# Neighbourhood attention: scores as two 16-bit products instead of three, with stacked keys and query copies spread tile-innermost

## The chip, the cores and the metric

The kernel runs on one core of one Trainium2 chip. Its time is the device time of one execution in microseconds (us). The kernel before took 3024.94 us (median of three runs, 3017.59 to 3025.9). The engines are named as in the profile: PE is the matrix engine (PEld its weight loads), DVE the vector engine, ACT the scalar engine, POOL the general-purpose engine, SP the engine that only issues DMA transfers here (SPq its queue).

## The reference, cut to what matters

The layer is a 7 x 7 neighbourhood attention over 8 images of 128 channels and 56 x 56 pixels, followed by a mixture of experts. The change touches only the attention scores, `q . k` for every pixel and head:

```
h, d = 16, 8
qkv = (layernorm_c(x) @ qkv_w.T);  q, k, v = qkv[0] * d**-0.5, qkv[1], qkv[2]
for a in range(7):
    ka = take(k, si + a, axis=rows)                 # si, sj: window starts, clipped at the border
    for c in range(7):
        kac = take(ka, sj + c, axis=cols)
        logits.append(einsum('bhijd,bhijd->bhij', q, kac) + bias_i[:, :, bj])
attn = softmax(stack(logits));  out = sum_t attn[..., t] * v_t;  y = out @ proj_w.T + proj_b
x = x + y
t = tokens(x);  t = t + top2_experts(layernorm_t(t), 8 experts of 128 -> 512 -> 128)
```

Everything is 32-bit. The kernel writes a 32-bit query or key as the sum of a 16-bit high part and a 16-bit low part, and multiplies the parts as 16-bit products (the profile counts one matmul instruction for each of these, and two for a 32-bit product).

## The kernel before, in words

**Tiles.** A tile is 4 x 4 = 16 pixels. Its keys are the 10 x 10 = 100 pixels round it. Eight heads of a tile (8 heads x 16 pixels = 128 columns) are one score matrix, 128 x 100; the other eight heads are a second one. A strip is one row of 14 tiles, a pair is two strips, and there are 7 pairs in an image and 56 in all. A unit is two neighbouring tiles with their 16 heads: 4 score matrices. There are 14 units in a pair, 784 in all.

**Scores** (`scores`, L495 to L512). The stationary operand of each product is a query tile spread over the 128 columns: partition 8h + e holds dimension e of head h and is zero in the columns of every other head. The moving operand is the 10 x 10 key window, read in place from `kimg`, which holds the image's keys as a bf16 high half and an fp16 low half, 128 partitions (16 heads x 8 dimensions) each. Three products add up in PSUM: high query with high key, high query with low key, low query with high key. Only 64 of the 128 partitions of each product carry the eight heads at hand. One unit has 12 such matmuls.

**Queries.** `a_q` on PE (L475) makes q for a pair. ACT copies it to `qring` as bf16 (`a_q`, L1017), DVE writes the remainder as fp16 (`a_q_l`, L656); high and low interleave as the two halves of a 32-bit word. SP then copies it to the spread tensor `qexp` (stored in `held`), one DMA for each of the 16 heads (`spread_q`, L331), each with 28 tiles of 16 words a partition. `qexp` is double-buffered by the parity of the pair.

**Keys.** `a_k` on PE (L479), ACT copies the high half straight into `kimg` (L1024), DVE writes the low half (L664).

**Rest of a unit.** DVE adds the bias and takes the row minimum (L678), ACT takes the exponential (L1061), PE transposes (L520), ACT evicts (L1069), PE multiplies by the values (`weigh`, L533), DVE normalises and picks each head's own columns (L690, L697, L708), POOL splits off a low half (L962), and PE folds the heads and projects once per strip (L546, L492).

**Order.** The order on each engine is written out by hand. `body(I, J, par)` handles the attention of pair J and, in between its 14 units, the layer norm and the q, k, v of pair I = J + 3 and the routing of pair J - 2. On PE unit m runs `scores(m)`, `transposes(m - 3)`, `weigh(m - 4)`; then, in units 1, 3, 8, 9, 10 and 12, the mean, variance, spread, q, k and v matmuls of pair I. All of these use one PSUM bank, so q, k and v follow each other through ACT and DVE. On DVE unit m runs the bias of m and the normalising of m - 5. SP's queue for a body is: store of the last pair's first strip, load of the next input, 12 window loads of values (`windows`, L343 and L346), `spread_q(J + 1)`, a store, a load, 12 more window loads, and the store of the values of pair I (`store_v`). The pairs run in a loop with 8 bodies unrolled.

After the last pair the experts run; the change does not touch them.

Of the kernel before, what the change touches and what calls it, by code (L numbers as in the profile page):

```python
# [33 lines left out]
TS = 4  # L34
# [20 lines left out]
LAG = 3  # L55
# [26 lines left out]
WIN_DMAS = 16 * (KW + 2)  # L82


def build(nc, x, qkv_w_t, rpb, proj_w_t, proj_b, w_router, w1, b1, w2, b2, cst, win, cst2, out):
# [9 lines left out]
    with ExitStack() as ctx:  # L95
# [47 lines left out]
        def asb(name, shape, dt=FP32):  # L143
# [5 lines left out]
        kimg_h, kimg_l = kimg[:, 0], kimg[:, 1].bitcast(FP16)  # L149
# [3 lines left out]
        qexp = held[:].rearrange("p (a s t h q) -> p a s t h q", a=2, s=2, t=NTILE, h=HEADS)  # L153
# [73 lines left out]
            var_done ve_done root_done spread_done xn_done q_done q_h q_out k_done k_h k_out v_done v_out v_store q_exp0 q_exp1  # L227
# [6 lines left out]
        with nc.Block() as block:  # L234
# [65 lines left out]
            def _(sp):  # L300
# [22 lines left out]
                def spread_q(J, par):  # L323

                    sp.wait_ge(s["q_out"], J + 1)
                    if isinstance(J, int) and J < 2:
                        sp.wait_ge(s["zeroed"], par + 1)
                    else:
                        sp.wait_ge(s["s_done"], UPP * (J - 1))
                    for h in range(HEADS):  # L330
                        sp.dma_start(qexp[h * HD:(h + 1) * HD, par, :, :, h, :].rearrange("p s t q -> p (s t) q"),  # L331
                                     qring[h * HD:(h + 1) * HD, bass.ds((J % QRING) * PAIR, PAIR)]
                                     .rearrange("p (t q) -> p t q", q=NQ)).then_inc(s[f"q_exp{par}"], 16)
# [33 lines left out]
                def body(I, J, par):  # L367
# [5 lines left out]
                    if J is None:  # L373
                        if fetch:
                            load_x(I + 1)
                        if I == 0:
                            spread_q(0, 0)
                        store_v(I)
                        if I == 1:
                            windows(0, 0, False)  # L380
                        return
# [17 lines left out]
                    if I is not None:  # L399
                        store_v(I)  # L400
# [30 lines left out]
            def _(pe):  # L431
# [63 lines left out]
                def scores(J, m, par):  # L495
                    st, u = divmod(m, UNITS)
                    if m == 0:
                        pe.wait_ge(s[f"q_exp{par}"], 16 * HEADS * (J // 2 + 1))
                    if m >= 2 or not (isinstance(J, int) and J == 0):
                        pe.wait_ge(s["max_done"], UPP * J + m - 1)  # L500
                    base = krow(J, st) * W
                    for t in range(2):
                        tile = 2 * u + t
                        k0 = min(max(TS * tile - 3, 0), W - KW)
                        k_h, k_l = (bass.AP(half.tensor, half.offset + base + k0, [list(half.ap[0]), [W, KW], [1, KW]])
                                    for half in (kimg_h, kimg_l))
                        for blk in range(2):
                            q_h, q_l = (half[:, par, st, tile, 8 * blk:8 * blk + 8, :].rearrange("p h q -> p (h q)")
                                        for half in (qexp_h, qexp_l))
                            for n, (a_, b_) in enumerate(((q_h, k_h), (q_h, k_l), (q_l, k_h))):  # L510
                                mm = pe.matmul(ps_s[m % 2][:, 2 * t + blk, :], a_, b_, start=n == 0, stop=n == 2)  # L511
                    mm.then_inc(s["s_done"], 1)  # L512
# [73 lines left out]
                def body(I, J, par):  # L586
                    if J is not None:
                        pe.wait_ge(s["k_out"], J + 2 if not isinstance(J, int) else min(J + 2, PAIRS))
# [31 lines left out]
            def _(v):  # L620
# [29 lines left out]
                def a_q_l(I):  # L650
                    v.wait_ge(s["q_h"], I + 1)
                    for st in range(2):
                        hi, lo = (bass.AP(half.tensor, half.offset + 2 * ((I % QRING) * PAIR + st * STRIP) + odd,
                                          [list(half.ap[0]), [2 * TS, TS], [2 * NQ, NTILE], [2, TS]])
# [6 lines left out]
                def a_k_l(I):  # L661
                    v.wait_ge(s["k_h"], I + 1)
                    at_ = bass.ds(within(I % NPAIR, 0, NPAIR - 1) * PAIR, PAIR)
                    v.tensor_tensor(kimg_l[:, at_], ps_a[:, 0:PAIR], kimg_h[:, at_], ALU.subtract).then_inc(s["k_out"], 1)  # L664
# [336 lines left out]
            def _(a):  # L1001
# [7 lines left out]
                def a_q(I, par):  # L1009
                    a.wait_ge(s["q_done"], I + 1)  # L1010

                    if not (isinstance(I, int) and I < QRING):
                        a.wait_ge(s[f"q_exp{(par + LAG) % 2}"], 16 * HEADS * ((I - (QRING - 2)) // 2))
                    for st in range(2):
                        dst = bass.AP(qring_h.tensor, qring_h.offset + 2 * ((I % QRING) * PAIR + st * STRIP) + 1,
                                      [list(qring_h.ap[0]), [2 * TS, TS], [2 * NQ, NTILE], [2, TS]])
                        i = a.activation(dst, ps_a[:, st * STRIP:(st + 1) * STRIP]  # L1017
                                         .rearrange("p (r t c) -> p r t c", r=TS, c=TS), ACT.Copy)
                    i.then_inc(s["q_h"], 1)

                def a_k(I):
                    a.wait_ge(s["k_done"], I + 1)
                    at = within(I % NPAIR, 0, NPAIR - 1) * PAIR
                    a.activation(kimg_h[:, bass.ds(at, PAIR)], ps_a[:, 0:PAIR], ACT.Copy).then_inc(s["k_h"], 1)  # L1024
# [461 lines left out]
```

## Time and profile before

| | us |
|---|---|
| median of three runs | 3024.94 |
| the profiled execution, its span | 3025.4 |
| of it, from the first score matmul to the end of attention | about 2135 |
| of it, experts | about 808 |

| engine | busy us over the span | share |
|---|---|---|
| PE | 2700.1 | 89% |
| PE weight loads | 2406.2 | 80% |
| DVE | 2264.9 | 75% |
| ACT | 2114.8 | 70% |
| POOL | 1583.0 | 52% |

The span is that of the program's first to last instruction and equals the time of the run. The shares are means over two stages with different limits; the attention stage has to be read for itself. In the prediction a body is the work between the first score matmuls of two successive pairs.

### The profile page before, as it was taken

The numbers are of one execution on the slowest core, as the hardware profiler recorded it, in microseconds if no ns is written. First come the engines' busy times: TensorE is split into PE (matmuls) and PEld (weight loads), VectorE is DVE, ScalarE is ACT, GpSimd is POOL, SyncE is SP. The second block draws the span as 40 slices with busy tenths as digits, with TensorE's granted clock in tenths as the row PEclk, the third lists the DMA queues.
The fourth block names the chain that finished last, engine by engine and source line by source line (L and its number), as shares of the span: only waits on it lengthen the run. The fifth ranks groups of instructions, "written<-read, shape, count | busy, mean of one in ns | idle before, by whom it ended". The sixth has DMA issues, their size and how long they took to land. (4 is left out here: it accounts for less than half of the span.)

```text
span 3025.4 us, 112172 instructions
## 1 busy us (share of the span) xinstructions
PE 2700.1 (89%) x31346; PEld 2406.2 (80%) x31451; DVE 2264.9 (75%) x12559; ACT 2114.8 (70%) x5724; POOL 1583.0 (52%) x2025
## 2 busy tenths in 40 slices
PE   4799999999999998999999999999957999999833
PEld 2789999899989998999899989999945766776622
DVE  2568888787878886888688878888876788888756
ACT  1468888788877886888688768888856777777600
POOL 2125555455545554555455545555574777777700
PEclk9799999999999999999999999999978999999955
DMA  2565566466546564556555555656556545444387
GB/s 48 134 129 120 128 124 124 106 132 123 125 100 127 125 128 100 125 124 125 110 123 124 126 116 123 123 123 126 135 101 127 117 117 117 114 115 118 89 270 243
DMA packets 714051, 378.55 MB, mean 125 GB/s; under 512 B 422528, under 2 KB 669984, under 8 KB 713504
## 3 DMA queue, kind: packets, MB, share of 16 engines
q1 hardware_dynamic: 660704, 235.97, 40.6%
q10 hardware_dynamic: 24192, 81.67, 9.3%
q0 software_dynamic: 28608, 54.48, 6.1%
q8 instruction: 237, 3.88, 0.6%
q14 instruction: 310, 2.54, 0.3%
HBM read 233.43 MB, written 98.11 MB: 110 GB/s over the span
## 5 line engine op out<-in xcount | busy, mean ns | idle before, releaser
L1061 ACT ACTIVATE pr<-sc,nmx 128x100 f32<-128x100 f32 x3136 | 923.8, 369 | 62.1 <-DVE nmx L678 61.1
L962 POOL TENSOR_TENSOR oml<-om 128x256 f16<-128x256 f32 x784 | 479.6, 612 | 920.7 <-DVE om L708 904.1
L533 PE MATMUL bank<-vwin,pt 100*128 100x65 f32 x6272 | 809.3, 273 | 36.8 <-DVE om L708 28.2
L678 DVE CUSTOM_DVE_ANT_0 sc<-bank,near 128x100 f32<-128x100 f32 x3136 | 633.6, 257 | 263.7 <-PE bank L511 221.6
L533 PEld LDWEIGHTS bank<-vwin,pt 100*128 100x128 f32 x6272 | 776.8, 195 | 55.0 <-ACT pt L1069 39.6
L511 PE MATMUL bank<-kimg,held 128*128 (+2 forms) x9408 | 631.8, 216 | 43.4 <-issue 26.1
L511 PEld LDWEIGHTS bank<-kimg,held 128*128 128x128 bf16 (+1 forms) x9408 | 565.0, 101 | 91.1 <-issue 60.0
L1069 ACT ACTIVATE pt<-bank 100x512 f32<-100x512 f32 x784 | 460.6, 587 | 235.2 <-PE bank L520 220.1
L1405 ACT ACTIVATE work<-bank,b_sb 128x512 f32<-128x512 f32 (+1 forms) x735 | 436.2, 699 | 169.0 <-PE bank L1281 169.0
L1387 POOL DMA_INDIRECT yrows<-ye,meta x420 | 448.5, 1068 | 156.9 <-issue 115.2
L930 POOL DMA_INDIRECT xrows<-rows,idx x448 | 433.9, 969 | 114.9 <-issue 75.5
L520 PE MATMUL bank<-cst_sb,pr 128*100 128x128 f32 x3136 | 479.6, 276 | 0.0
L708 DVE TENSOR_TENSOR om<-bank,orec 128x128 f32<-128x128 f32 x1568 | 383.0, 285 | 32.0
L1332 DVE TENSOR_TENSOR work<-work 128x512 bf16<-128x512 f32 x420 | 290.5, 692 | 103.4 <-ACT work L1405 93.9
L1281 PE MATMUL bank<-xT,held 128*128 128x512 bf16 x1156 | 268.6, 381 | 71.9 <-DMA xT<-xrows 42.9
L520 PEld LDWEIGHTS bank<-cst_sb,pr 128*100 128x100 f32 x3136 | 318.1, 130 | 0.3
L1295 PEld LDWEIGHTS bank<-held,work 128*128 128x128 bf16 x5040 | 290.1, 98 | 24.5
L1295 PE MATMUL bank<-held,work 128*128 x5040 | 298.4, 219 | 0.0
L1281 PEld LDWEIGHTS bank<-xT,held 128*128 x1260 | 115.6, 98 | 191.8 <-issue 67.7
L678 DVE DVE_READ_ACCUMULATOR2_ANT nmx<- 128x1 f32 x3136 | 259.2, 83 | 2.9
L697 DVE TENSOR_TENSOR orec<-bank,rec 128x32 f32<-128x32 f32 x784 | 150.0, 191 | 27.1
L1315 PE MATMUL bank<-cst_sb,ys 112*128 112x112 f32 x224 | 56.5, 407 | 100.8 <-DVE ys L1361 100.8
(132 smaller groups left out, 2999.5 us busy)
## 6 DMA issues: line engine op xcount, KB each, us to landing
vwin<-v_pix SPq DMA_DIRECT2D x1120, 60.5 KB
near<-bias_rows ACTq DMA_DIRECT2D x112, 600.0 KB, 4.7
work<-yrows SPq DMA_DIRECT2D x112, 224.0 KB, 3.9
held<-qring SPq DMA_DIRECT2D x896, 14.0 KB
v_pix<-vrow SPq DMA_DIRECT2D x56, 225.8 KB
xin<-in_x SPq DMA_DIRECT2D x56, 224.0 KB
xres<-in_x SPq DMA_DIRECT2D x112, 112.0 KB
x<-xres SPq DMA_DIRECT2D x112, 112.0 KB
```

What stands on the lines that cost most here:

```text
L511: mm = pe.matmul(ps_s[m % 2][:, 2 * t + blk, :], a_, b_, start=n == 0, stop=n == 2)
L520: mm = pe.transpose(ps_t[m % 2][0:NKEY, k * 128:(k + 1) * 128], pr[:, ring(m, par), k, :], ident)
L533: mm = pe.matmul(ps_av[m % 2][:, 2 * t + blk, :], pt[:, m % 2, 2 * t + blk, :], vwin[:, st, 2 * u + t, 64 * blk:64 * blk + 65], start=True ...
L678: i = v.tensor_tensor_reduce(out=sc[:, ring(m, par), k, :], in0=ps_s[m % 2][:, k, :], in1=near[:, st, ct, k, :], scale=-1.0, scalar=-MASKE ...
L930: g.indirect_dma_start(out=xrows, out_offset=bass.IndirectOffsetOnAxis(ap=idx[:, par, j, n:n + 1], axis=0), in_=rowsi[:, par, j, n, :], in ...
L962: g.tensor_tensor(oml[:, st, u], om[:, st, u], om_h[:, st, u], ALU.subtract).then_inc(s["oml_done"], 1)
L1061: i = a.activation(pr[:, r, k, :], sc[:, r, k, :], ACT.Exp, bias=nmx[:, r, k:k + 1], scale=-1.0)
L1069: i = a.activation(pt[:, m % 2].rearrange("p a q -> p (a q)"), ps_t[m % 2][0:NKEY, :], ACT.Copy)
L1281: mm = pe.matmul(ps_h[f][:, :], a_[:, w], xT[:, r % XR, part, :], start=n == 0, stop=n == 2)
L1295: mm = pe.matmul(o[:, g * C:(g + 1) * C], a_[:, slot, tok], b_[:, w], start=f == 0 and g == 0 and n == 0, stop=f == FC - 1 and g == 3 and ...
L1387: g.indirect_dma_start(out=yrows, out_offset=bass.IndirectOffsetOnAxis(ap=meta[:, r, q, 1:2].bitcast(U32), axis=0), in_=ye[:, r % XR, q, : ...
L1405: j = a.activation(h[:, slot], ps_h[f][:, :], ACT.Relu, bias=b1_sb[:, bass.ds(e * FC + f, 1)])
```

## The change

Queries are copied to both partition halves, and for each block of eight heads the key image holds 64 partitions of high halves and 64 of low halves. One product of the high query with this stack gives high x high + high x low, one of the low query gives low x high + low x low: two matmuls per score matrix instead of three. The DMAs that spread queries double (each head goes to both halves), and the tensor is laid out so that the tile index is innermost: each DMA writes one contiguous run of 448 words a partition, and a tile's 128 columns are 28 words (112 bytes) apart instead of one word (4 bytes). `qring` is laid out the same way, so that the pixels that ACT and DVE write next to each other are 28 words apart. The keys go through a small tensor `kt` and four more DMAs per pair (`stack_k`) into `kimg`.

```diff
+Q_DMAS = 16 * 2 * HEADS
...
-        kimg_h, kimg_l = kimg[:, 0], kimg[:, 1].bitcast(FP16)
+        kt = asb("kt", [C, 2, PAIR], BF16)
...
-        qexp = held[:].rearrange("p (a s t h q) -> p a s t h q", a=2, s=2, t=NTILE, h=HEADS)
+        qexp = held[:].rearrange("p (a b h q t) -> p a b h q t", a=2, b=2, h=HEADS // 2, q=NQ)
...
                     for h in range(HEADS):
-                        sp.dma_start(qexp[h * HD:(h + 1) * HD, par, :, :, h, :].rearrange("p s t q -> p (s t) q"),
-                                     qring[h * HD:(h + 1) * HD, bass.ds((J % QRING) * PAIR, PAIR)]
-                                     .rearrange("p (t q) -> p t q", q=NQ)).then_inc(s[f"q_exp{par}"], 16)
+                        blk, hb = divmod(h, HEADS // 2)
+                        for half in (0, 64):
+                            sp.dma_start(qexp[half + hb * HD:half + (hb + 1) * HD, par, blk, hb].rearrange("p q t -> p (q t)"),
+                                         qring[h * HD:(h + 1) * HD, bass.ds((J % QRING) * PAIR, PAIR)])\
+                                .then_inc(s[f"q_exp{par}"], 16)
+
+                def stack_k(I):
+
+                    sp.wait_ge(s["k_out"], I + 1)
+                    at_ = bass.ds(within(I % NPAIR, 0, NPAIR - 1) * PAIR, PAIR)
+                    for blk in range(2):
+                        for part in range(2):
+                            to = 64 * (blk ^ part)
+                            sp.dma_start(kimg[to:to + 64, blk, at_], kt[64 * blk:64 * blk + 64, part]).then_inc(s["k_in"], 16)
...
                     if I is not None:
+                        stack_k(I)
                         store_v(I)
...
-                        k_h, k_l = (bass.AP(half.tensor, half.offset + base + k0, [list(half.ap[0]), [W, KW], [1, KW]])
-                                    for half in (kimg_h, kimg_l))
                         for blk in range(2):
-                            q_h, q_l = (half[:, par, st, tile, 8 * blk:8 * blk + 8, :].rearrange("p h q -> p (h q)")
-                                        for half in (qexp_h, qexp_l))
-                            for n, (a_, b_) in enumerate(((q_h, k_h), (q_h, k_l), (q_l, k_h))):
-                                mm = pe.matmul(ps_s[m % 2][:, 2 * t + blk, :], a_, b_, start=n == 0, stop=n == 2)
+                            stack = kimg[:, blk]
+                            k_hl = bass.AP(stack.tensor, stack.offset + base + k0, [list(stack.ap[0]), [W, KW], [1, KW]])
+                            for n, half in enumerate((qexp_h, qexp_l)):
+                                mm = pe.matmul(ps_s[m % 2][:, 2 * t + blk, :],
+                                               half[:, par, blk, :, :, st * NTILE + tile].rearrange("p h q -> p (h q)"), k_hl,
+                                               start=n == 0, stop=n == 1)
...
-                        pe.wait_ge(s["k_out"], J + 2 if not isinstance(J, int) else min(J + 2, PAIRS))
+                        pe.wait_ge(s["k_in"], 64 * J + 128 if not isinstance(J, int) else 64 * min(J + 2, PAIRS))
...
-                        dst = bass.AP(qring_h.tensor, qring_h.offset + 2 * ((I % QRING) * PAIR + st * STRIP) + 1,
-                                      [list(qring_h.ap[0]), [2 * TS, TS], [2 * NQ, NTILE], [2, TS]])
+                        dst = bass.AP(qring_h.tensor, qring_h.offset + 2 * ((I % QRING) * PAIR + st * NTILE) + 1,
+                                      [list(qring_h.ap[0]), [4 * NTILE * TS, TS], [2, NTILE], [4 * NTILE, TS]])
...
                 def a_k(I):
                     a.wait_ge(s["k_done"], I + 1)
-                    at = within(I % NPAIR, 0, NPAIR - 1) * PAIR
-                    a.activation(kimg_h[:, bass.ds(at, PAIR)], ps_a[:, 0:PAIR], ACT.Copy).then_inc(s["k_h"], 1)
+                    if not (isinstance(I, int) and I == 0):
+                        a.wait_ge(s["k_in"], 64 * I)
+                    a.activation(kt[:, 0], ps_a[:, 0:PAIR], ACT.Copy).then_inc(s["k_h"], 1)
```

`a_q_l` on DVE takes the new `qring` order as `a_q` does, and `a_k_l` writes `kt[:, 1]`.

On PE, in a unit of the first unrolled bodies that is followed by the first unit of the next pair, before the change (L511 are scores, L520 transposes, L533 `weigh`; an `x` count adds to the row above it):

```order
L511 MATMUL bank<-kimg,held 128x100 [waits max_done]
L511 MATMUL bank<-kimg,held 128x100 x11
L520 MATMUL bank<-cst_sb,pr 100x128 [waits th_done,exp_done]
L520 MATMUL bank<-cst_sb,pr 100x128 x3
L533 MATMUL bank<-vwin,pt 128x65 [waits om_done,th_done]
L533 MATMUL bank<-vwin,pt 128x65 x3
...
L511 MATMUL bank<-kimg,held 128x100 [waits max_done,q_exp1,k_out]
```

The same place on PE after the change, where L523, L534 and L547 are the scores, the transposes and `weigh`:

```order
L523 MATMUL bank<-kimg,held 128x100 [waits max_done]
L523 MATMUL bank<-kimg,held 128x100 x7
L534 MATMUL bank<-cst_sb,pr 100x128 [waits th_done,exp_done]
L534 MATMUL bank<-cst_sb,pr 100x128 x3
L547 MATMUL bank<-vwin,pt 128x65 [waits om_done,th_done]
L547 MATMUL bank<-vwin,pt 128x65 x3
...
L523 MATMUL bank<-kimg,held 128x100 [waits max_done,q_exp1,k_in]
```

Eight score matmuls stand where twelve stood, and the first of a pair waits for the stacked keys (`k_in`, counted by DMAs) instead of DVE's write (`k_out`).

On SP, the rows of one body before the change, from the spread of the queries (`held<-qring`) to the store of the values (`v_pix<-vrow`):

```order
L331 DMA held<-qring 8x28x16 [waits s_done,q_out]
L331 DMA held<-qring 8x28x16 x15
L358 DMA x<-xres 128x224 [waits proj_out]
L354 DMA xres<-in_x 128x224 [waits x1_store0]
L343 DMA vwin<-v_pix 10x12x129 [waits av_done,v_store]
L343 DMA vwin<-v_pix 10x12x129 x9
L346 DMA vwin<-v_pix 100x1x129 x2
L354 DMA xres<-in_x 128x224 [waits x1_store1]
L365 DMA xt<-x 128x448 [waits r_logit]
L321 DMA v_pix<-vrow 112x4x129 [waits v_out]
```

The same stretch of SP's queue after the change:

```order
L334 DMA held<-qring 8x448 [waits s_done,q_out]
L334 DMA held<-qring 8x448 x31
L370 DMA x<-xres 128x224 [waits proj_out]
L366 DMA xres<-in_x 128x224 [waits x1_store0]
L355 DMA vwin<-v_pix 10x12x129 [waits av_done,v_store]
L355 DMA vwin<-v_pix 10x12x129 x9
L358 DMA vwin<-v_pix 100x1x129 x2
L366 DMA xres<-in_x 128x224 [waits x1_store1]
L377 DMA xt<-x 128x448
L345 DMA kimg<-kt 64x448 [waits k_out]
L345 DMA kimg<-kt 64x448 x3
L322 DMA v_pix<-vrow 112x4x129 [waits v_out]
```

The 16 spreading DMAs of 8 x 28 runs become 32 of 8 runs, and four key DMAs, the first with a wait for DVE's low half, stand ahead of the store of the values. In the loop a register instruction stands ahead of each of the 16 before, and ahead of each two of the 32 after.

## Rows read from the trace of the kernel before

**Rows 1.** Busy time by stretch: start:end, us, engines (instructions), granted clock, DMA share, GB/s.
```profile
82.00:2217.00 2135.00, 2042.29 (x24688) 1928.48 (x24687) 1661.13 (x11575) 1648.36 (x4933) 1074.19 (x1523) 0.97 0.58 122
2217.00:3025.40 808.40, 622.42 (x6567) 456.58 (x6670) 582.64 (x956) 457.47 (x771) 490.37 (x463) 0.86 0.57 141
```

**Rows 2.** The same view, two successive bodies in the middle of the attention.
```profile
1286.00:1323.05 37.05, 36.18 (x447) 34.20 (x445) 29.84 (x209) 29.76 (x90) 19.83 (x29) 1.00 0.61 124
1323.05:1360.10 37.05, 36.16 (x447) 34.17 (x445) 30.02 (x209) 29.66 (x90) 19.87 (x29) 1.00 0.57 123
```

**Rows 3.** Timeline of PE, units 9 to 12: start, us, instructions [idle before <-releaser].
```profile
1310.47 0.97 PE L475 MATMUL bank<-xn,qkv_w_sb 128*128 128x448 f32 x2
...
1313.51 1.02 PE L479 MATMUL bank<-xn,qkv_w_sb 128*128 128x448 f32 x2 [0.17 <-DVE qring L656]
...
1315.82 1.00 PE L533 MATMUL bank<-vwin,pt 100*128 100x65 f32 x8
...
1318.53 1.08 PE L533 MATMUL bank<-vwin,pt 100*128 100x65 f32 x8 [0.64 <-DVE om L708]
```

**Rows 4.** Timeline of weight loads in the same units: score, routing and value matmuls.
```profile
1314.52 0.29 PEld L578 LDWEIGHTS bank<-hots,ones_b 112*112 112x112 bf16 x4
...
1314.70 0.67 PEld L511 LDWEIGHTS bank<-kimg,held 128*128 128x128 bf16 x12
...
1315.71 0.97 PEld L533 LDWEIGHTS bank<-vwin,pt 100*128 100x128 f32 x8
```

**Rows 5.** Timeline of the folding's weight loads, second and last of 28.
```profile
1210.90 0.10 PEld L546 LDWEIGHTS bank<-fold_b,oml 128*128 128x128 f16 x1
...
1211.55 0.10 PEld L546 LDWEIGHTS bank<-fold_b,oml 128*128 128x128 f16 x1
```

**Rows 6.** Timeline of ACT and DVE, the q and k copies of that body.
```profile
1311.76 0.69 ACT L1017 ACTIVATE qring<-bank 128x224 f32 x2 [1.33 <-DMA held<-qring]
...
1312.76 0.70 DVE L656 TENSOR_TENSOR qring<-bank,qring 128x224 f32 x2 [0.39 <-ACT qring L1017]
...
1315.38 0.53 ACT L1024 ACTIVATE kimg<-bank 128x448 f32 x1
...
1316.20 0.62 DVE L664 TENSOR_TENSOR kimg<-bank,kimg 128x448 f32 x1 [1.19 <-ACT kimg L1024]
...
1317.90 0.49 DVE L708 TENSOR_TENSOR om<-bank,orec 128x128 f32<-128x128 f32 x2
```

**Rows 7.** Groups by line: mean ns of one, of the copies of q and k.
```profile
L656 DVE TENSOR_TENSOR qring<-bank,qring 128x224 f32 (+1 forms) x112 | 39.9, 400 | 30.8 <-ACT qring L1017 26.9 <-issue 4.0
...
L664 DVE TENSOR_TENSOR kimg<-bank,kimg 128x448 f32 (+1 forms) x56 | 35.0, 624 | 64.4 <-ACT kimg L1024 64.4
```

**Rows 8.** Timeline of SP's queue over a body and the start of the next.
```profile
1221.51 4.59 SPq L343 DMA_DIRECT2D vwin<-v_pix  x10
...
1228.37 14.33 SPq L331 DMA_DIRECT2D held<-qring  x16
...
1258.57 4.62 SPq L343 DMA_DIRECT2D vwin<-v_pix  x10
...
1265.46 4.40 SPq L331 DMA_DIRECT2D held<-qring  x5
```

**Rows 9.** Waits of SP's queue: us in total, times, longest.
```profile
SPq L339 <- PE bank L533: 94.2, 48, 8.3
SPq L358 <- DVE xres L718: 92.2, 43, 11.4
```

**Rows 10.** Issue time of one DMA by source line: ns min/median/max.
```profile
L331 SPq DMA_DIRECT2D held<-qring x896: 732/733/2722, 39.2 to 2179.1; - x180
L343 SPq DMA_DIRECT2D vwin<-v_pix x1120: 282/287/1859, 66.7 to 2199.1; - x187
L354 SPq DMA_DIRECT2D xres<-in_x x112: 328/370/994, 120.5 to 2209.8; - x112
```

More of the change, by code:

```diff
@@ L226, in build @@
             x_in mean_done xc_done sq_done sub_done th_done oml_done
-            var_done ve_done root_done spread_done xn_done q_done q_h q_out k_done k_h k_out v_done v_out v_store q_exp0 q_exp1
+            var_done ve_done root_done spread_done xn_done q_done q_h q_out k_done k_h k_out k_in v_done v_out v_store q_exp0 q_exp1
             v_in0 v_in1 s_done max_done exp_done t_done av_done rec_done orec_done om_done
@@ L399, in body @@
                     if I is not None:
+                        stack_k(I)
                         store_v(I)
@@ L497, in scores @@
                     if m == 0:
-                        pe.wait_ge(s[f"q_exp{par}"], 16 * HEADS * (J // 2 + 1))
+                        pe.wait_ge(s[f"q_exp{par}"], Q_DMAS * (J // 2 + 1))
                     if m >= 2 or not (isinstance(J, int) and J == 0):
@@ L652, in a_q_l @@
                     for st in range(2):
-                        hi, lo = (bass.AP(half.tensor, half.offset + 2 * ((I % QRING) * PAIR + st * STRIP) + odd,
-                                          [list(half.ap[0]), [2 * TS, TS], [2 * NQ, NTILE], [2, TS]])
+                        hi, lo = (bass.AP(half.tensor, half.offset + 2 * ((I % QRING) * PAIR + st * NTILE) + odd,
+                                          [list(half.ap[0]), [4 * NTILE * TS, TS], [2, NTILE], [4 * NTILE, TS]])
                                   for half, odd in ((qring_h, 1), (qring_l, 0)))
@@ L662, in a_k_l @@
                     v.wait_ge(s["k_h"], I + 1)
-                    at_ = bass.ds(within(I % NPAIR, 0, NPAIR - 1) * PAIR, PAIR)
-                    v.tensor_tensor(kimg_l[:, at_], ps_a[:, 0:PAIR], kimg_h[:, at_], ALU.subtract).then_inc(s["k_out"], 1)
+                    v.tensor_tensor(kt[:, 1], ps_a[:, 0:PAIR], kt[:, 0], ALU.subtract).then_inc(s["k_out"], 1)
                 def add_bias(J, m, par):
@@ L1012, in a_q @@
                     if not (isinstance(I, int) and I < QRING):
-                        a.wait_ge(s[f"q_exp{(par + LAG) % 2}"], 16 * HEADS * ((I - (QRING - 2)) // 2))
+                        a.wait_ge(s[f"q_exp{(par + LAG) % 2}"], Q_DMAS * ((I - (QRING - 2)) // 2))
                     for st in range(2):
-                        dst = bass.AP(qring_h.tensor, qring_h.offset + 2 * ((I % QRING) * PAIR + st * STRIP) + 1,
-                                      [list(qring_h.ap[0]), [2 * TS, TS], [2 * NQ, NTILE], [2, TS]])
+                        dst = bass.AP(qring_h.tensor, qring_h.offset + 2 * ((I % QRING) * PAIR + st * NTILE) + 1,
+                                      [list(qring_h.ap[0]), [4 * NTILE * TS, TS], [2, NTILE], [4 * NTILE, TS]])
                         i = a.activation(dst, ps_a[:, st * STRIP:(st + 1) * STRIP]
```

## The prediction

> **What bounds the kernel now.** I read the busy time by stretch first. Attention takes 2135 us of the profiled execution, the experts 808 us, which the change leaves alone [rows 1]. Two bodies in the middle take 37.05 us each: PE is busy for 36.2 us of it at full granted clock (the 2.4 GHz level), DVE for 29.9, ACT for 29.7 [rows 2]. So PE sets the pace, and nothing else is far behind: DVE has 7.1 us of air in a body. The timeline of PE says where its missing 0.9 us goes. In unit 10 it waits for DVE's low half of q before the k matmul (0.17 us), in unit 12 for DVE's head picking before `weigh` (0.64 us); everywhere else its instructions follow each other [rows 3]. Both waits belong to one chain, q matmul, two copies, k matmul, two copies, through one PSUM bank.
>
> SP does no arithmetic, but its queue is nearly as full as PE. From one spread to the next is 37.09 us, like a body, and 14.33 us of that is the spread itself [rows 8]. SP's only large waits sum to 186 us, over 56 bodies 3.3 us each [rows 9]; so it has some 33.8 us of work in a body.
>
> **The change part by part.**
>
> *Score products.* Twelve weight loads of a unit start within 0.67 us, of which the last one lasts 0.10: one pair of load and matmul every 52 ns [rows 4]. Four of twelve go: 0.21 us a unit, 2.9 us a body, 163 us over 784 units. This is all on PE's path, and it is the ceiling of the gain.
>
> *Weight loads with a long step.* The 128 columns of a query tile now lie 112 bytes apart, not 4. No row shows such a load. Folding alternates columns 4 bytes apart (`om`) with contiguous ones (`oml`) and starts one each 25 ns (0.65 us over 26) [rows 5], so a short step is free and a load hides well below 52 ns. Dearer loads in the trace: 16-bit loads of 112 columns start every 52 ns (0.29 less the last 0.13, over 3), which would be 59 ns for 128 columns; 32-bit loads of 128 columns with their matmuls every 111 ns (0.97 less 0.19, over 7) [rows 4]. So eight products cost between 8 x 52 = 0.42 us and 8 x 111 = 0.89 us where twelve cost 0.62; at 78 ns each nothing is won. I take 52, the row of these same operands, because the load may slow from 25 to 52 ns before the matmul stream stops hiding it.
>
> Two rules of the Trainium skill meet here. Its page "SBUF — State Buffer", Specifications (TRN2), wants at least two hits on a 16-byte line for full bandwidth; at 112 bytes a column each column is a line of its own. The trace agrees only as far as it goes: four columns on a line cost the same as eight. "TensorE: Matmul & The Clock Gate", Weight-path perf modes, lets the fast load of 128 16-bit columns take steps of up to 1,024 elements; the new step is 56. By the second rule alone the sum stands as above; the first gives it a rival, priced below.
>
> *Copies of q.* ACT's and DVE's two instructions each write (DVE also reads) words 112 bytes apart. DVE pays 400 ns for 224 elements and 624 for 448 [rows 7], so 224 elements cost 224 ns; if each took twice as long, that is 0.22 us per instruction, 0.9 us for the four, and all of it ahead of the k matmul, for which PE already waits. Between 0 and 0.9; I take 0.45.
>
> *Copies of k.* Same sizes, other destination. The added wait of ACT on the key DMAs of the pair before, and of PE's body on those two pairs back, are for transfers issued most of a body earlier. Queued behind ACT's wait are the exponentials; if the DMAs were late, DVE and PE would stall. I cost it at nothing as long as SP keeps pace.
>
> *What PE does not get.* Units 10 to 12 are paced by the chain, not by PE: between the end of the q matmul (1311.4) and `weigh` (1318.53) stand ACT's and DVE's copies, and the k matmul [rows 3, 6]. PE's waits there grow by what it saves there, 3 x 0.21 = 0.6 us. In the routing units before them DVE must follow faster; a body can lose there between 0 and another 0.6 us (three units' saving). I take 0.25, nearer to none since DVE has 7.1 us of air. A body becomes 37.05 - 2.9 + 0.6 + 0.45 + 0.25 = 35.4 us.
>
> *SP.* The 16 old DMAs cost 0.907 us each ((14.33 - 0.73) / 15), issue 0.733 and 0.17 between them [rows 8, 10], 14.5 us in all. The new ones are 32, with one run per partition instead of 28. No row shows one on 8 partitions. The nearest is the window load on 10 partitions: 0.287 us to issue [rows 10], 0.48 from start to start ((4.59 - 0.29) / 9) [rows 8]. The second of each two has no register instruction ahead, so I take 0.42: 13.4 us. Bounds: 0.29 (no gap at all), 0.54 (the 128-partition form, 0.37 and a gap of 0.17), and 0.907 (as now). Four key DMAs of 0.54 add 2.2 us. SP's work becomes 33.8 - 14.5 + 13.4 + 2.2 = 34.9 us, just under the 35.4 of PE. The first unit of a pair also needs the spread to have landed. It ended at 1265.46 + 14.33 = 1279.8 [rows 8], 6.2 us before the next body at 1286.0 [rows 2]. A spread that is 1 us shorter in a body that is 1.65 us shorter leaves more than 5 us, so this wait stays hidden.
>
> *Sum.* 53 bodies x (37.05 - 35.4 = 1.65) = 87 us. The last three bodies have no q, k, v chain: 3 x 2.9 = 9 us. Together 96 us, 3025.4 - 96 = about **2930 us**. The profiled execution (3025.4) and the median (3024.94) agree, so no correction.
>
> **The rivals.**
>
> *1. The whole gain.* Stepped copies are free and DVE follows: 3025 - 163 = 2862 us. Against it stand the waits that are there already. It is the low end.
>
> *2. SP's queue becomes the end.* It decides from 33.8 - 14.5 + 2.2 + 32p = 37.05, that is p = 0.49 us per spreading DMA. For it: the spreading DMAs are the slowest to issue of the three forms [rows 10], and each now comes twice. Against it: the old ones have 28 runs a partition, the new ones a single one. At p = 0.54 a body takes 38.8 us, 53 x 1.7 = 93 us slower: 3118 us. With all 36 DMAs at the old 0.907 it takes 33.8 - 14.5 + 32.7 = 52.0 us, 53 x 14.9 = 790 us slower: 3815 us.
>
> *3. Stepped weight loads.* Above 78 ns per product the change loses. At the 32-bit rate of 111 ns a unit pays 0.89 for 0.62: + 0.27 x 784 = 212 us, 3237 us. At 59 ns the unit still wins 0.15 instead of 0.21, and the forecast becomes about 2975. For it: the profile has no load with such a step; against it, 25 ns leaves a factor of two. This is what the skill's line rule would do if it bit harder than twofold.
>
> *4. Given back.* PE gains and hands all of it to DVE (heavy units) or to SP at p near 0.47: 2985 to 3025 us. DVE's 29.9 us in 35.4 speak against it; for it, that `body` puts DVE's routing steps into units 5 to 13, beside the q and k copies.
>
> **How the numbers follow.** Forecast with the whole gain as its edge: 0.58, own range 2862 to 2985. Given back: 0.13, of which half would still be told from no change. SP's queue: 0.16. Stepped loads: 0.13. A measurement of this kernel tells some 0.3% (9 us) from no change. Faster 0.58 + 0.08 = 0.66, same 0.07, slower 0.27 (two rivals less what of them ends near zero). The range that leaves out 2 in 10 runs from the ceiling, 2862, to 3110, so that it holds the mild half of the SP rival and of the stepped loads.
>
> **What would show it.** Right: 8 score loads of a unit in some 0.46 us (7 x 52 and the last one's 0.10); PE's share of the middle bodies still near 0.95 and body length near 35.4; its wait before the k matmul at 0.6 to 1.2 us; spread DMAs at about 0.42 us from start to start, SP still with short waits at the window loads. Wrong: score loads more than 60 ns apart (rival 3); PE's first score matmul of a body waiting on `held<-qring`, with SP's waits gone (rival 2); DVE without air in units 5 to 10 and PE waiting there on `nmx` or `om` (rival 4); ACT's q copies beyond 0.6 us each.

## The result: slower, with SP's queue as the bound and a second stall behind it

The changed kernel takes 3584.88 us (median of four runs, 3579.06 to 3597.27) against 3025.09 us: a ratio of 1.1875, 95% interval 1.1846 to 1.1904. The forecast was 2930 us, in a range up to 3110. The profiled execution has a span of 3595.4 us.

Busy time by stretch of the changed kernel (start:end, us, then PE, PEld, DVE, ACT and POOL, granted clock, DMA share, GB/s): the attention, the experts, one body of SP, and stretches of PE around it: up to the k matmul, from there on, and two parts of the latter.

```profile
82.00:2790.00 2708.00, 2285.10 (x21590) 2143.83 (x21591) 1746.67 (x11582) 1735.29 (x4941) 1075.38 (x1523) 0.81 0.47 106
2790.00:3595.40 805.40, 642.51 (x6650) 455.30 (x6646) 581.46 (x950) 456.42 (x768) 489.93 (x463) 0.87 0.55 141
1532.38:1581.35 48.97, 42.29 (x390) 39.97 (x389) 31.43 (x208) 31.23 (x89) 19.79 (x28) 0.79 0.42 103
1531.52:1544.20 12.68, 9.43 (x99) 8.82 (x95) 10.22 (x65) 9.55 (x27) 5.61 (x8) 1.00 0.31 88
1544.20:1569.04 24.84, 21.41 (x150) 19.76 (x150) 11.76 (x81) 11.63 (x34) 7.92 (x12) 0.59 0.40 87
1544.20:1555.20 11.00, 11.00 (x71) 10.53 (x71) 6.43 (x49) 5.87 (x18) 4.21 (x7) 0.55 0.11 25
1560.43:1569.04 8.61, 8.61 (x45) 7.53 (x45) 3.68 (x25) 3.45 (x8) 2.16 (x3) 0.50 0.67 105
```

The experts are as before. Attention is 573 us longer than in [rows 1], 48.4 us a body over 56 in place of 38.1. PE has 3098 matmuls fewer there, and yet is busy for 243 us more: the granted clock is 0.81 where it was 0.97.

SP's queue over the same body (start, us from the first issue to the end of the last):

```profile
1532.38 24.62 SPq L334 DMA_DIRECT2D held<-qring  x32
...
1568.05 2.59 SPq L345 DMA_DIRECT2D kimg<-kt  x4
...
1581.35 24.21 SPq L334 DMA_DIRECT2D held<-qring  x32
```

Issue time of one spreading DMA (ns min/median/max):

```profile
L334 SPq DMA_DIRECT2D held<-qring x1792: 666/666/1552, 42.1 to 2747.3; - x200
```

Half of SP's body is the spread: (24.62 - 0.67) / 31 = 0.773 us from issue to issue, where 0.42 was taken, and it is nearly as slow to issue as the old one, 0.666 us against 0.733 [rows 10]. The transfers do not hold the issues up: in the trace's packet records of this spread the first packet of each DMA from the second to the thirty-first starts 1.31 to 1.38 us after the start of its issue, and this lag does not grow. SP's two waits of [rows 9] have nearly gone (us in total, times, longest):

```profile
SPq L370 <- DVE xres L731: 38.1, 5, 15.9
SPq L351 <- PE bank L547: 28.1, 25, 5.4
```

66 us where there were 186: the queue hardly ever waits for the engines, so it sets the body.

PE's timeline around the k matmul and the next pair's first scores:

```profile
1539.95 1.00 PE L547 MATMUL bank<-vwin,pt 100*128 100x65 f32 x8
1544.20 1.02 PE L493 MATMUL bank<-xn,qkv_w_sb 128*128 128x448 f32 x2 [3.25 <-DVE qring L670]
...
1547.01 1.81 PE L547 MATMUL bank<-vwin,pt 100*128 100x65 f32 x8
...
1560.43 0.88 PE L523 MATMUL bank<-kimg,held 128*128 x8 [3.43 <-DMA held<-qring]
```

The second wait, 3.43 us, is SP's: the scores stand until the spread has landed. The first has nothing to do with SP. In [rows 3] it was 0.17 us; now PE stands for 3.25 us behind the copies of q, which ACT and DVE need 2.2 us each for (0.7 in [rows 6]):

```profile
1539.49 2.17 ACT L1030 ACTIVATE qring<-bank 128x224 f32 x2 [1.32 <-PE bank L489]
1541.99 2.15 DVE L670 TENSOR_TENSOR qring<-bank,qring 128x224 f32 x2 [1.60 <-ACT qring L1030]
```

The same copies one by one over the whole run (ns min/median/max):

```profile
L1030 ACT ACTIVATE qring<-bank x112: 1154/1339/1512, 37.7 to 2649.7; 128x224 f32 x96, 128x224 bf16<-128x224 f32 x16
...
L670 DVE TENSOR_TENSOR qring<-bank,qring x112: 1149/1261/1385, 39.9 to 2652.0; 128x224 f32 x96, 128x224 f16<-128x224 f32 x16
```

After the first wait `weigh` takes 1.81 us instead of 1.00: the granted clock has gone from 1.00, in the 12.7 us that end with the wait, to 0.59 over the 24.8 us after it. SP's wait lies within these 24.8 us. The 11.0 us between the two waits are granted 0.55, and the 8.6 us behind SP's wait 0.50, which is the lower level (1.2 GHz): each of the two waits has a slow stretch behind it.

So two explanations compete. **A**: SP's queue stretches the body. **B**: the copies with their 112-byte step do it, by PE's wait and the low clock behind it. **C**, the stepped loads, is the smallest: at full clock a unit's scores now begin 0.49 us before its transposes, 61 ns for each of the eight products in place of 52 [rows 4]:

```profile
1533.34 0.65 PE L523 MATMUL bank<-kimg,held 128*128 x8
1533.83 0.60 PE L534 MATMUL bank<-cst_sb,pr 128*100 128x128 f32 x4
```

### The profile page after: what moved, and what is told of

It reads as the page before. It is cut to its first block and busy times, and to the rows that moved or that the text cites. A ratio compares the mean times of both kernels' runs of the same rounds, so it can differ in the third digit from the quotient of the medians.

```text
span 3595.4 us, 107269 instructions
## 1 busy us (share of the span) xinstructions
PE 2956.4 (82%) x28314; PEld 2616.7 (73%) x28315; DVE 2350.8 (65%) x12559; ACT 2201.7 (61%) x5724; POOL 1583.8 (44%) x2025
## 5 line engine op out<-in xcount | busy, mean ns | idle before, releaser
L691 DVE CUSTOM_DVE_ANT_0 sc<-bank,near 128x100 f32<-128x100 f32 x3136 | 645.2, 261 | 607.4 <-PE bank L523 563.1
L547 PE MATMUL bank<-vwin,pt 100*128 100x65 f32 x6272 | 933.8, 300 | 10.6 <-issue 6.4
L547 PEld LDWEIGHTS bank<-vwin,pt 100*128 100x128 f32 x6272 | 916.5, 224 | 19.0 <-issue 11.3
L523 PE MATMUL bank<-kimg,held 128*128 (+1 forms) x6272 | 568.8, 241 | 237.6 <-DMA held<-qring 188.8
L523 PEld LDWEIGHTS bank<-kimg,held 128*128 128x128 bf16 (+1 forms) x6272 | 534.9, 154 | 282.9 <-issue 258.2
L534 PE MATMUL bank<-cst_sb,pr 128*100 128x128 f32 x3136 | 570.0, 314 | 0.0
L534 PEld LDWEIGHTS bank<-cst_sb,pr 128*100 128x100 f32 x3136 | 386.5, 151 | 2.2
L1295 PE MATMUL bank<-xT,held 128*128 128x512 bf16 x1260 | 291.3, 381 | 49.0 <-DMA xT<-xrows 41.9
L493 PE MATMUL bank<-xn,qkv_w_sb 128*128 128x448 f32 x112 | 87.5, 879 | 181.8 <-DVE qring L670 181.8
L1030 ACT ACTIVATE qring<-bank 128x224 f32 (+1 forms) x112 | 121.3, 1337 | 102.5 <-PE bank L489 52.0
```

The costliest lines, as they stand in the source:

```text
L523: mm = pe.matmul(ps_s[m % 2][:, 2 * t + blk, :], half[:, par, blk, :, :, st * NTILE + tile].rearrange("p h q -> p (h q)"), k_hl, start=n = ...
L534: mm = pe.transpose(ps_t[m % 2][0:NKEY, k * 128:(k + 1) * 128], pr[:, ring(m, par), k, :], ident)
L547: mm = pe.matmul(ps_av[m % 2][:, 2 * t + blk, :], pt[:, m % 2, 2 * t + blk, :], vwin[:, st, 2 * u + t, 64 * blk:64 * blk + 65], start=True ...
L691: i = v.tensor_tensor_reduce(out=sc[:, ring(m, par), k, :], in0=ps_s[m % 2][:, k, :], in1=near[:, st, ct, k, :], scale=-1.0, scalar=-MASKE ...
L1295: mm = pe.matmul(ps_h[f][:, :], a_[:, w], xT[:, r % XR, part, :], start=n == 0, stop=n == 2)
```

## The experiments

Eleven kernels, the four that go through DRAM (dram_old, dram_new, dram_early and dram_twice) with four runs each, the others with one. The kernel before took 3015.56 us beside half_spread, plain_copies, half_plain and products_only, 3024.76 (3012 to 3046) beside prices, layout_only, dram_old and dram_new, 3022.74 beside before_plus16, dram_early and dram_twice. Of the edits the lines that matter are shown. The first three take away A and B apart and together.

**half_spread** spreads each head to one partition half only.

```diff
...
-                        for half in (0, 64):
+                        for half in (0,):
```

> The changed kernel with each head of the queries copied to one partition half only: 16 spreading DMAs in place of 32; what is left out is the product of the low key half (or high, for the second block). Theory A, SP's queue alone sets the body: SP's work falls from 49.0 us (body length read from the trace of after) by 16 x 0.77 = 12.4 us to 36.6 us, the body follows to 37 to 39 us, the time to 3020-3130 us. Theory B, the stepped q copies set it (PE waits 3.25 us for DVE's low half of q, and after the wait 24.8 us run at a granted clock of 0.59): that stays, the body stays at 45 to 48.5 us, the time at 3420-3600 us. Both together, each enough for its part: a body of 40 to 45 us, 3180-3420 us.

**plain_copies** has the q copies 4 bytes apart again.

```diff
...
-    [list(qring_h.ap[0]), [4 * NTILE * TS, TS], [2, NTILE], [4 * NTILE, TS]])
+    [list(qring_h.ap[0]), [2 * TS, TS], [2 * NQ, NTILE], [2, TS]])
```

> The changed kernel, but ACT and DVE write q in the old order of words (4 bytes apart, as in the kernel before), while spreading and loads stay as changed; the pixels then stand under the wrong tiles. Theory A (SP's queue alone): SP's 36 partition-to-partition DMAs are untouched, the body stays at 48 to 49 us, 3550-3600 us, and PE now waits longer for the spread, about 11 us a body. Theory B (stepped copies and the low clock after their wait): PE's wait before the k matmul falls from 3.25 to about 0.5 us, the clock stays up, body 35.5 to 37 us, 2950-3025 us.

**half_plain** has both edits.

> Both edits: 16 spreading DMAs and q written 4 bytes apart (the low key product and the order of pixels are left out). Theories A and B agree on a body near SP's 36.6 us or PE's 35.9 (37.05 - 14 x (0.62 - 0.49) + 0.6): 2970-3025 us. If a third cause holds (the stepped weight loads, theory C, more than the 61 ns from load to load that the trace of after shows at full clock) the time stays above 3100 us.

Measured: 3323.67, 3577.76 and 2998.8 us, the first in the range expected if both hold, the second in A's, the third in the one that A and B share. Curing the copies alone gains 7 us of 3585, less than the kernel before differs between these runs; curing SP alone gains 261; curing both gains 586. That is how two bounds stand one behind the other: A sets the time, and B would set 3324 if A were gone. First half_spread: the page's busy times, a wait of PE, a wait of SP (us in total, times, longest):

```profile
PE 2882.6 (87%) x28314; PEld 2551.8 (77%) x28315; DVE 2348.8 (71%) x12559; ACT 2198.5 (66%) x5724; POOL 1589.3 (48%) x2025
```

```profile
PE bank L493 <- DVE qring L670: 180.7, 56, 4.4
```

```profile
SPq L370 <- DVE xres L731: 290.1, 52, 14.2
```

then two waits of PE in plain_copies:

```profile
PE bank L523 <- DMA held<-qring: 397.1, 48, 11.4
...
PE bank L493 <- DVE qring L670: 21.7, 49, 1.5
```

then busy times and a wait of PE in half_plain:

```profile
PE 2669.0 (89%) x28314; PEld 2349.2 (78%) x28315; DVE 2267.3 (76%) x12559; ACT 2114.4 (71%) x5724; POOL 1588.2 (53%) x2025
```

```profile
PE bank L493 <- DVE qring L670: 22.3, 51, 1.5
```

In half_spread SP waits again (290 us for `xres`), so it is off the path. In plain_copies PE's wait for the copies goes (21.7) and the wait for the spread grows to 397 us: the time saved is only waited elsewhere. Half_spread against half_plain sizes B: 158 us of waits and 214 us more PE busy time for the same instructions, 372 us, of which 325 reach the end. More than half of B is the clock. PE's timeline in half_spread, where no other long wait disturbs it, shows how far one wait reaches:

```profile
1519.65 1.00 PE L547 MATMUL bank<-vwin,pt 100*128 100x65 f32 x8
...
1523.91 1.86 PE L493 MATMUL bank<-xn,qkv_w_sb 128*128 128x448 f32 x2 [3.25 <-DVE qring L670]
...
1527.78 1.81 PE L547 MATMUL bank<-vwin,pt 100*128 100x65 f32 x8
...
1539.36 1.00 PE L547 MATMUL bank<-vwin,pt 100*128 100x65 f32 x8
```

and the stretch behind the wait by busy time and granted clock:

```profile
1523.90:1536.80 12.90, 12.89 (x75) 11.96 (x75) 7.20 (x54) 6.80 (x22) 4.23 (x7) 0.50 0.59 85
```

Here 12.9 us at half speed follow a wait of 3.25: an estimated 6 us lost beside the 3. Over all 56 bodies the mean is less, 214 / 56 = 3.8 us beside 158 / 56 = 2.8.

**products_only** takes the other part alone: two products, stacked keys and 32 spreading DMAs, all in the old layout.

```diff
...
-        qexp = held[:].rearrange("p (a b h q t) -> p a b h q t", a=2, b=2, h=HEADS // 2, q=NQ)
+        qexp = held[:].rearrange("p (a s t b h q) -> p a s t b h q", a=2, s=2, t=NTILE, b=2, h=HEADS // 2)
```

> Two products with stacked keys and both halves of the queries, but in the old layout (tile outermost, columns 4 bytes apart, q written 4 bytes apart); the 32 spreading DMAs have 28 runs a partition each. Theory A: at 0.907 us each SP's work is 33.8 - 14.5 + 29.0 + 2.6 = 50.9 us a body, 53 x 13.9 = 737 us more than before: 3760 us. Theories B and C: cheap copies and unstepped loads, the body falls to 34.5-35.5 us, 2900-2970 us.

3717.74 us, as A has it: cheap copies and short-step loads (a load of `held` takes 97 ns in place of 150) help nothing while SP issues 32. SP's spread, and PE's wait for it:

```profile
1588.43 26.75 SPq L334 DMA_DIRECT2D held<-qring  x32
```

```profile
PE bank L524 <- DMA held<-qring: 501.2, 48, 15.0
```

**layout_only** is its counterpart: the new layout with three products and 16 DMAs.

```diff
...
-        qexp = held[:].rearrange("p (a s t h q) -> p a s t h q", a=2, s=2, t=NTILE, h=HEADS)
+        qexp = held[:].rearrange("p (a h q t) -> p a h q t", a=2, h=HEADS, q=NQ)
```

> One part of the change alone: the tile-innermost layout (contiguous spreading DMAs, q written 112 bytes apart, loads 112 bytes apart), with the old three products, 16 spreading DMAs and keys written in place. SP's work is 33.8 - 14.5 + 16 x 0.77 = 31.6 us, below PE's, so theory A (SP's queue alone) leaves the body at 37.05 us plus at most 14 x 12 x 9 ns = 1.5 us for the loads: 3025-3105 us. Theory B (stepped copies behind which PE waits, and the low clock after): half_spread against half_plain was 325 us, or 6.1 us a body; on top of the loads' 1.5 that makes 44.7 us, 3425 us (3350-3480).

3410.07 us, with SP waiting for `xres` again and PE waiting for the copies:

```profile
SPq L357 <- DVE xres L717: 441.0, 57, 13.3
```

```profile
PE bank L478 <- DVE qring L655: 172.3, 56, 4.4
```

B is real by itself, and of its expected size. Each half of the change alone makes the kernel slower, for a different reason.

**before_plus16** adds to the kernel before 16 idle DMAs behind each spread, and a wait for those of the body before.

```diff
...
+                        sp.wait_ge(s["k_in"], 256 * J)
+                    for h in range(HEADS):
+                        sp.dma_start(spare[h * HD:(h + 1) * HD], qkv_w_sb[h * HD:(h + 1) * HD]).then_inc(s["k_in"], 16)
```

> The kernel before with nothing changed but 16 idle DMAs put behind each spread on SP's queue: SBUF to SBUF, 8 partitions, 384 words each, into a spare tensor that nothing reads. No copy, load or product differs. Theory A (SP's queue by itself stretches the body once its work is longer than PE's): 33.8 + 16 x 0.77 = 46.1 us a body, 53 x 9.1 = 480 us more: 3505 us (3420-3560). If the addresses, which are fixed here, issue for 0.6 us: 43.4 us, 3360. If SP's queue is not what stretches the body: 3025.

3458.07 us. SP's queue, two bodies:

```profile
1306.81 13.88 SPq L332 DMA_DIRECT2D held<-qring  x16
1320.81 10.76 SPq L338 DMA_DIRECT2D spare<-qkv_w_sb  x16
...
1351.42 13.88 SPq L332 DMA_DIRECT2D held<-qring  x16
1365.43 12.51 SPq L338 DMA_DIRECT2D spare<-qkv_w_sb  x16
```

From spread to spread 44.6 us, where it was 37.1 [rows 8]. The added wait costs nothing here: 0.12 us lie between the end of a spread and the first idle DMA. This shows A with no other change: 16 issues whose data nobody reads cost 435 us.

**prices** replaces the spread by pairs of DMAs of other forms.

```diff
+                        sp.dma_start(to(0, half, half + 8), qring[0:8, at_]).then_inc(done, 16)
+                        sp.dma_start(to(1, half, half + 8), frm(half, 8)).then_inc(done, 16)
...
```

> Price of a DMA issue by form. The spread of the queries is replaced by 22 DMAs of other forms on SP's queue, each form twice in a row from a source line of its own (the scores are then of other numbers; the spread by heads is left out): 448 words a partition from SBUF to SBUF on 8, 16, 32, 64 and 128 partitions, the same from DRAM to SBUF on 8, 16, 64 and 128, and 16 words a partition on 8 partitions from either. Theory 'both ends in SBUF': each SBUF to SBUF form issues in 0.55 to 0.70 us at any partition count and length, each DRAM to SBUF form in 0.28 to 0.40. Theory 'few partitions': the 8-partition forms cost 0.6 to 0.7 us from either source, and it falls to 0.35 to 0.4 at 128 from either. Theory 'bytes': 16 words cost half of 448 or less. The time itself tells nothing here.

Issue time by source line (ns min/median/max): SBUF to SBUF on 8, 16 and 128 partitions of 448 words and on 8 of 16 words (L342, L346, L352, L360); DRAM to SBUF on 8, 16 and 128 (L344, L358, L354).

```profile
L342 SPq DMA_DIRECT2D held<-qring x112: 702/759/1039, 45.7 to 2836.3; - x112
L344 SPq DMA_DIRECT2D held<-q_rows x112: 283/320/928, 47.4 to 2837.9; - x112
L346 SPq DMA_DIRECT2D held<-qring x112: 566/605/1715, 48.2 to 2838.9; - x112
L352 SPq DMA_DIRECT2D held<-qring x112: 596/607/2275, 52.0 to 2843.4; - x112
L354 SPq DMA_DIRECT2D held<-q_rows x112: 370/534/2147, 53.3 to 2844.7; - x112
L358 SPq DMA_DIRECT2D held<-q_rows x112: 347/462/597, 55.7 to 2847.0; - x112
L360 SPq DMA_DIRECT2D held<-qring x112: 718/748/1079, 56.8 to 2848.6; - x112
```

From SBUF to SBUF an issue costs 0.59 to 0.76 us at any length and partition count (the lowest is 32 partitions, whose row is left out); from DRAM 0.32 on 8 partitions, 0.46 on 16 and 0.53 on 128. The first theory comes nearest, but both of its ranges are exceeded, and the two sources are far apart only on few partitions: on 128 they cost 0.61 and 0.53. A run of 28 times the words costs 11 ns more (759 for 748), so longer runs alone could not make these issues cheap. 128 partitions from DRAM took 0.53 here and, with half the words, 0.37 in [rows 10]; why is not settled. (Its time, 3692.28 us, has no bearing.)

The Trainium skill, "Perfetto Trace Analysis", What "DMA-bound" means, names this state: the issuing engine's sequencer is solid with DMA slices, and that window is descriptor generation, not data movement. The trace agrees that the queue is full and the transfers are not the limit, with 24.6 us of 49.0 in the spread at a DMA share of 0.42. The section goes on that large descriptors are what matters then. The copies from SBUF to SBUF disagree: 28 runs of 64 bytes became one of 1792, and the issue went from 0.733 to 0.666 us. The loads from DRAM below agree: 2.0 us from start to start in 28 runs (dram_old), 0.85 in one (dram_new).

The last four look for a version that keeps the two products. **dram_old** and **dram_new** send q and the key halves through DRAM: 16 loads instead of 32 SBUF copies, each head to 16 neighbouring partitions. dram_new also turns the loops of the q copies round, so that they write 4 bytes apart in the new layout.

```diff
+                        src = bass.AP(q_rows.tensor, J * (C * PAIR) + h * HD * PAIR, [[0, 2], [PAIR, HD], [1, PAIR]])
+                        sp.dma_start(qexp[2 * hb * HD:2 * (hb + 1) * HD, par, blk, hb].rearrange("p q t -> p (q t)"), src)\
...
-    [list(qring_h.ap[0]), [4 * NTILE * TS, TS], [2, NTILE], [4 * NTILE, TS]])
+    [list(qring_h.ap[0]), [4 * NTILE * TS, TS], [4 * NTILE, TS], [2, NTILE]])
-    .rearrange("p (r t c) -> p r t c", r=TS, c=TS), ACT.Copy)
+    .rearrange("p (r t c) -> p r c t", r=TS, c=TS), ACT.Copy)
```

> The two products, in the old layout (q and loads 4 bytes apart), but queries and key halves go through DRAM: one DMA stores a pair's q, 16 DMAs load it, each head to 16 neighbouring partitions (8 for the high key half, 8 for the low); two DMAs store the key halves, one loads the stack a body later. If a DRAM-side DMA issues in about 0.45 us from start to start, SP's work is 33.8 - 14.5 + 16 x 0.45 + 1.9 = 28.4 us, off the path, and the body is PE's: 37.05 - 2.9 + 0.6 = 34.8 us, 2905 us (2880-2940). If the 7168 runs of 64 bytes of a spread land late, or the issue stays at 0.9 us, 2960-3050 us.

> The same way through DRAM, in the new layout (tile innermost, one run of 448 words a partition, loads 112 bytes apart), with the q copies of ACT and DVE reordered so that they write 4 bytes apart and read PSUM 16 bytes apart. If the write step alone made the copies dear, they fall from 1261-1337 ns back to about 415 and 400 ns, the clock stays up, and only the loads' 61 ns in place of 52 separates it from dram_old: 8 x 14 x 9 ns = 1.0 us a body, 2960 us (2930-2990). If the step of reading costs as much, PE waits some 3 us a body again: 3200-3350 us.

Both missed: 4616.39 us (ratio 1.5218, 1.5102 to 1.5335) and 3634.86 us (1.2006, 1.1921 to 1.209). dram_old, SP's spread and PE's wait for the key stack; then dram_new, the same and ACT's q copy by source line (ns min/median/max):

```profile
1534.89 31.59 SPq L336 DMA_DIRECT2D held<-q_rows  x16
```

```profile
PE bank L537 <- DMA kimg<-k_rows: 1425.6, 54, 35.0
```

```profile
1548.39 13.38 SPq L336 DMA_DIRECT2D held<-q_rows  x16
```

```profile
PE bank L537 <- DMA kimg<-k_rows: 491.4, 54, 14.6
```

```profile
L1044 ACT ACTIVATE qring<-bank x112: 433/452/479, 37.7 to 2697.0; 128x224 f32 x96, 128x224 bf16<-128x224 f32 x16
```

One part came as expected: with the loops turned the copies take 452 ns again (1336 in half_spread), so it was the step in `qring` that made them dear: ACT's of writing, DVE's of writing and of reading the high half. Two did not. A load from DRAM that repeats its source or takes it in 28 pieces issues in 0.85 or 2.0 us from start to start, not 0.45; and I had put the load of the key stack at the end of SP's body, behind the spread, where PE waited 9 us a body for it in dram_new. **dram_early** moves that load to the start of the body; **dram_twice** also stores q twice, so that each of the 16 loads is plain.

```diff
...
+                    if not (isinstance(J, int) and J > PAIRS - LAG):
+                        load_k(J + LAG - 1)
                     windows(J, 1, tail and J == PAIRS - 1)
...
-    src = bass.AP(q_rows.tensor, J * (C * PAIR) + h * HD * PAIR, [[0, 2], [PAIR, HD], [1, PAIR]])
+    src = bass.AP(q_rows[blk].tensor, J * (C * PAIR) + hb * 2 * HD * PAIR, [[PAIR, 2 * HD], [1, PAIR]])
```

> dram_new with the load of the key stack moved to the start of a body, ahead of the windows and the spread, so that PE's first score no longer waits 9 us for it. The 16 spreading DMAs keep their 0.84 us. SP's work is 33.8 - 14.5 + 13.4 + 2.3 = 35.0 us, PE's body 35.9 (loads at 61 ns): if PE sets the end, 2965 us (2940-2990); if SP's queue still does, with the waits that it keeps, 3010-3090.

> dram_early, but q is stored twice to DRAM (four DMAs of 64 partitions, 0.55 us each), so that each of the 16 loads reads 16 rows in one plain run of addresses: 0.56 us from start to start (the 16-partition row of the price list, 0.46, and 0.1 between) in place of 0.84. SP's work is 33.8 - 14.5 + 9.0 + 2.2 + 1.9 = 32.4 us. If PE sets the end in both, the same 2965 us (2940-2990) as dram_early; if SP's queue sets it in dram_early, 2.6 us a body better than that, up to 138 us.

3081.24 us (ratio 1.0208, 1.0176 to 1.0241) and 2969.05 us (0.9813, 0.9793 to 0.9834). Both lie where they were expected, dram_early in the range with SP's queue as the end. Between the two only SP's DMAs differ, the 16 loads (13.8 us in a body, and 8.9) and the stores of q (one, and four), and 112 us go with them. In dram_early PE still waits for the spread:

```profile
PE bank L537 <- DMA held<-q_rows: 51.5, 24, 9.3
```

dram_twice, two bodies by busy time, SP's spread, and PE's k matmul:

```profile
1288.00:1359.30 71.30, 69.05 (x779) 65.13 (x779) 59.90 (x417) 59.54 (x179) 39.30 (x55) 1.00 0.67 161
```

```profile
1309.62 8.89 SPq L336 DMA_DIRECT2D held<-q_rows  x16
```

```profile
1314.33 1.02 PE L511 MATMUL bank<-xn,qkv_w_sb 128*128 128x448 f32 x2 [0.37 <-DVE qring L688]
```

35.65 us a body at full clock, PE's pace again. With neither SP nor the copies in the way, this version with two products is 1.9% faster than the kernel before (interval 1.7% to 2.1%), and so beats both kernels.

## Why the prediction was wrong, point by point

- **The step that failed is SP's: "The nearest is the window load on 10 partitions ... so I take 0.42".** Measured 0.773. The nearest row was not the one with the fewest partitions but the one with the same two ends: the old spread, SBUF to SBUF, 0.733 to issue. I had blamed its 28 runs, and no row said so. The same formula with the measured prices, 33.8 - 14.5 + 32 x 0.773 + 2.6 = 46.6 us and the 1.2 us of waits that are left, gives 47.8 against 48.4 found. Rival 2 was the right mechanism. Its break-even, 0.49, and the end "all 36 DMAs at the old 0.907" (3815) enclosed the result; the range stopped at 3110 and left that end out. Three of the signs named for being wrong are in the trace: score loads 61 ns apart, PE's first scores of a body waiting on `held<-qring` with SP's waits gone, and ACT's q copies far beyond 0.6 us each.
- **Copies of q: 0.22 us each at most, 0.45 in all.** Mis-sized: ACT went from about 415 to 1339 ns, DVE from 400 to 1261, 3.6 us in all. I assumed at most a doubling; no row showed a step on the writing side, so the bound was a guess. What each of the 3 us brings after it, the clock, was not in the sum at all.
- **Stepped loads at 52 ns.** Measured 61, close to the 59 that was priced for rival 3: 8 x 9 ns x 14 = 1.0 us a body. In products_only, with a 4-byte step, a unit's scores begin 0.39 us before its transposes at full clock (1551.63 and 1552.02 us), 49 ns for each product, so the step does cost something. The line rule of the Trainium skill, "SBUF — State Buffer", Specifications (TRN2), can be at work here by 9 to 12 ns a product at most, and not by a factor; no run shows that the lines are the reason.
- **PE's body of 35.4 us.** Right, but only shown where SP and the copies are cured: 35.65 in two bodies of dram_twice. The products give 14 x (0.62 - 0.49) = 1.8 instead of 2.9, and the chain of q and k takes back 37.05 - 1.8 to 35.65, 0.4, instead of 1.3: two errors that cancel. The whole of dram_twice gains 54 us, not the 53 x 1.4 = 74 that such bodies would give; where the rest goes is open.
- **Keys at nothing.** Right for PE; on SP the four cost 2.6 us where 2.2 was taken.
- **The wait for the spread "stays hidden" with 5 us to spare.** It followed from the price of SP and fell with it.

## What to carry to other kernels

A queue that only issues is an engine with a budget: before doubling a transfer, add up its issues over a period, and price each by a row whose two ends are the same memories. Between SBUF and SBUF neither run length nor partition count moved the issue far here (0.59 to 0.76 us); from DRAM both did (medians of 0.32 to 1.6 us). When a bound is found, ask for the second one behind it: curing one of two may show nothing, and only an experiment with both cured tells. A wait that PE did not have before costs more than its length where the granted clock falls behind it: in half_spread 214 us beside 158.

## What the runs showed of the hardware that was not expected

- In prices an SBUF to SBUF DMA of 8 partitions issues in 0.75 us whether it carries 16 words a partition or 448; from DRAM 448 words take 0.32. In the changed kernel the same copy of 448 words takes 0.67; why it differs is open.
- Sixteen partitions from DRAM take (8.89 - 0.37) / 15 = 0.57 us from start to start as a plain run (dram_twice), 0.85 with a repeated source (dram_new), 2.0 with a repeated source and 28 pieces a partition (dram_old). Yet the window loads, with 12 pieces on each of 10 partitions, take 0.48 [rows 8]. What decides between them is open.
- Writing 16-bit values 112 bytes apart triples a copy of 224 elements on ACT (1339 ns against 414), and writing and reading them so triples one on DVE (1261 against 402). Reading PSUM 16 bytes apart instead costs ACT 40 ns (452, against 412 in plain_copies).
- A wait of 3.25 us on PE was followed by 12.9 us at the 1.2 GHz level in half_spread.
